# Two layers on eight cores: expert outputs scattered to token order by a number table, key sums two groups at a time

## The chip, the cores and the metric

One Trainium2 chip, all 8 of its NeuronCores. Each core runs the same program on its own batch row of 512 tokens by 256 features; nothing passes between cores. The metric is the device time of the slowest core, in microseconds (us).

## The reference

Two transformer layers in float32, T = 512, D = 256, each one normed input with a mixer and a feed-forward part beside each other:

```python
xn = layernorm(x)                       # layer zero
x  = x + mixer(xn) + moe(xn)
xn = layernorm(x)                       # layer one
x  = x + attention(xn) + routed_and_shared_ffn(xn)

# mixer: r, k, v, g and a decay w from xn and its neighbour tokens, 16 heads of K = 16
S = exp(w_t)[..., None] * S + k_t[..., None] * v_t[..., None, :]   # scan forward, and one backward
y_t = einsum('bhk,bhkv->bhv', r_t, S)                               # sum over the 16 keys
out = headnorm((y_f + y_b) * sigmoid(gate)) * ln_w + ln_b;  out = (out * g) @ Wo
# moe: the best 2 of 8 experts for each token, 704 hidden
y = W3[e] @ (silu(W1[e] @ x) * (W2[e] @ x));  out = sum_k score_k * y_k
```

## The kernel before

Layer zero has a head (norm, projections, routing), a long expert loop with the scans of the mixer woven into it, and an end that joins both. Layer one follows on the same engines.

**The expert loop.** Routing gives each of the 1,024 pairs of token and choice a slot in NJ = 15 jobs of 128 slots: 8 jobs are the first 128 slots of each expert, 7 more take what spills over (slots of jobs that nobody fills fetch nothing). The normed tokens (xn_tok, held in r's space) are scattered to slot order in scratch_xg by GpSimd (scatter_tokens, L486, eight indirect transfers of 128 rows); ScalarE's copy of r (L929) waits for them. Each job has two half steps s. TensorE's order in a step is written out: up(s) (L1101), the turn of a later job's tokens (turn_tokens, L1143), the down matmuls of the job before (L1134), the turn of the hidden product (turn_hidden, L1112), and at the steps in SUM_STEPS the key sums of one scan group (sum_keys, L1154). ScalarE makes the silu (L882) and copies hidden, tokens (L898) and outputs (copy_y, L904) out of PSUM. VectorE makes product(s) (L689) and, between the products, the scans.

**The scans.** 16 groups (c, q), each of VQ = 2 key indices over 128 partitions by 512 tokens. A group is three pieces: scan of one key forward and backward (L712, L714), the same of the other, then sum_ways (L719), outer of the next group (L699, k times v into kv) and weigh (L726, times r). fwd holds two groups' states in turn; scan(n) waits for the key sum of group n - 2. sum_keys(n) is two matmuls of 32 output columns into the rows of bank 7 that belong to its keys. The pieces are spread over the steps up to SCAN_STEPS = 28; the first half's y is gated (gate_y) after FIRST_HALF = 14.

**Queues.** SyncE (SP) issues in one hand-written order the token loads (load_tokens, L371), v rows for outer (load_values, L388), up and down weights of jobs 0 to 7 (L359, L364) and the stores of outputs to scratch_yg (store_y, L375); a wait of one holds all behind it. GpSimd fetches the weights of jobs 8 to 14 (gather_weights, L494, L499) and, when every output is stored, gathers them in token order with eight indirect transfers (gather_outputs, L510). Before a job's output buffer (ysb, two of them) is written again, copy_y waits for its store.

**The end of layer zero** ("the seam"). After the last scans come gate_y(1), centring and variance of heads (L744 to L751), Sqrt on ScalarE (L1000), norm_heads (L759), turn_back (L1167) and scale_back (L976), gate_heads (L764), mixer_out (L1173). VectorE adds it to x (residual, L770), then the two expert outputs of each token tile (combine, L787), takes statistics (L857, L778, L781), and GpSimd makes the power -0.5; layer one's norm_x (L1382) starts with it. Between these, layer one's first weight pieces are split into two f16 parts (high_ffn1 L968 on ScalarE, low_ffn1 L823 on VectorE); they are staged in v_rep, so their loads wait until the last outer is made.

The order in VectorE's end of layer zero:

```python
            low_ffn1(1)
            center_heads(1)
            variance_heads(1)
            ...
            low_ffn1(2)
            ...
            low_ffn1(3)
            residual()
```

## Time and profile before

| what | value |
|---|---|
| median of 3 runs | 395.31 us (394.13 to 398.04) |
| the profiled execution | 392.81 us; span of its slowest core (7) 391.1 us |
| TensorE busy | 338.8 us, 87% of the span |
| VectorE busy | 284.9 us, 73% |
| ScalarE busy | 152.5 us, 39% |
| GpSimd busy | 69.4 us, 18% |
| transfers | 53.80 MB, mean 138 GB/s |

The span runs from the first instruction of a core to its last, and the profiled execution has 1.7 us around it. The share of busy time is an average over a head, a loop, a seam and a second layer, each with another limit, so the rows below are read stage by stage. In a timeline row the first number is the start, the second the time from the first of the grouped instructions to the end of the last, and the bracket is how long the engine had been idle before and what released it.

### The profile page before, as it was taken

To read this page: it belongs to the slowest core of one execution; us is meant where nothing else is said; L and a number is where in the kernel's file an instruction comes from. 1 tells how busy PE (TensorE), PEld (TensorE's weight loads), DVE (VectorE), ACT (ScalarE), POOL (GpSimd) and SP (SyncE) were. 2 spreads that over 40 slices of the span, in tenths; PEclk is the share of its full clock that TensorE was granted. 3 is DMA by queue.
4 is the path that set the end of the run, shared out by engine and by line. 5 is a ranking of instruction groups with operands and counts; after the bars stand their busy time and mean duration, and the time that the engine had idled before them with its cause. 6 is when DMAs were issued, how large, how long until landed. Compare 5 with 4: busy or idle time off the path is not lost. (4 is left out here: it accounts for less than half of the span.)

```text
span 391.1 us, 5488 instructions; the slowest of 8 cores (385.2 to 391.1 us)
## 1 busy us (share of the span) xinstructions
PE 338.8 (87%) x1928; PEld 205.9 (53%) x1928; DVE 284.9 (73%) x453; ACT 152.5 (39%) x303; POOL 69.4 (18%) x75
## 2 busy tenths in 40 slices
PE   0795748999999988999999580899899999998996
PEld 0522213666666656666666360464444447776675
DVE  3899979999788996899994677499974342194112
ACT  1354443222222221222223540553775562547751
POOL 3372650000001220223510054310000000300000
PEclk9999887999999998999999956699999999999999
DMA  6997779899999999992007821000000000000001
GB/s 150 268 263 256 172 153 235 213 259 313 270 303 297 291 312 317 317 280 74 15 14 259 278 62 60 0 2 1 2 0 3 0 2 0 2 0 2 3 2 55
DMA packets 20860, 53.80 MB, mean 138 GB/s; under 512 B 7184, under 2 KB 11952, under 8 KB 19168
## 3 DMA queue, kind: packets, MB, share of 16 engines
q1 hardware_dynamic: 17616, 42.09, 39.2%
q0 software_dynamic: 2784, 11.02, 8.9%
q10 hardware_dynamic: 432, 0.34, 0.3%
q8 instruction: 16, 0.26, 0.3%
q14 instruction: 12, 0.10, 0.1%
HBM read 54.08 MB, written 6.03 MB: 154 GB/s over the span
## 5 line engine op out<-in xcount | busy, mean ns | idle before, releaser
L1101 PE MATMUL b_bank<-b_up_w,b_xgT 128*128 128x384 f32 (+2 forms) x300 | 80.6, 416 | 0.6 <-ACT b_xgT L898 0.6
L1101 PEld LDWEIGHTS b_bank<-b_up_w,b_xgT 128*128 128x128 f32 x300 | 52.6, 191 | 31.7 <-issue 13.5
L1134 PE MATMUL b_bank<-b_down_w,b_work 128*128 128x256 f32 x180 | 48.7, 400 | 1.2 <-ACT b_work L889 1.2
L1685 ACT ACTIVATE b_prob<-b_bank 128x384 f32<-128x384 f32 (+1 forms) x72 | 35.4, 542 | 14.5 <-PE b_bank L1867 14.3
L882 ACT ACTIVATE b_work<-b_bank 128x384 f32<-128x384 f32 (+1 forms) x30 | 13.9, 464 | 66.7 <-PE b_bank L1101 65.0
L712 DVE TENSOR_TENSOR_SCAN b_fwd<-consts,b_kv 128x512 f32<-128x512 f32 x32 | 38.8, 1213 | 0.0
L714 DVE TENSOR_TENSOR_SCAN b_bwd<-b_kv,consts 128x511 f32<-128x511 f32 x32 | 38.3, 1196 | 0.0
L1134 PEld LDWEIGHTS b_bank<-b_down_w,b_work 128*128 128x128 f32 x180 | 31.1, 192 | 10.3 <-issue 5.8
L1764 PE MATMUL b_bank<-b_xh,ffn 128*128 128x512 f16 x96 | 30.4, 379 | 0.0
L1863 PE MATMUL b_bank<-b_qT,b_kz 96*128 96x192 f16 (+4 forms) x128 | 27.3, 273 | 2.2 <-ACT b_prob L1685 2.0
L1019 PE MATMUL b_bank<-b_work 128*128 128x512 f16 x66 | 19.6, 455 | 10.9 <-ACT consts L929 7.5
L889 ACT ACTIVATE b_work<-b_bank 128x384 f32<-128x384 f32 x30 | 14.7, 490 | 25.6 <-PE b_bank L1112 17.6
L1867 PE MATMUL b_bank<-consts 128*128 128x128 bf16 (+1 forms) x128 | 23.9, 230 | 0.0
L689 DVE TENSOR_TENSOR b_work<-b_work,b_bank 128x384 f32<-128x384 f32 (+1 forms) x30 | 15.2, 507 | 11.8 <-ACT b_work L882 11.8
L494 POOL DMA_INDIRECT b_up_w<-in_ffn_up,b_weight_row x7 | 11.2, 1602 | 67.1 <-PE b_bank L1101 65.5
L1817 PE MATMUL b_bank<-ffn,b_hid 128*128 128x256 f32 x96 | 22.7, 382 | 0.0
L699 DVE TENSOR_TENSOR b_kv<-consts,b_v_rep 128x1024 f32<-128x1024 f32 x16 | 21.2, 1324 | 0.0
L1863 PEld LDWEIGHTS b_bank<-b_qT,b_kz 96*128 96x128 f16 x128 | 12.3, 97 | 16.4 <-ACT b_prob L1685 11.1
L1879 PE MATMUL b_bank<-b_prob,b_v 128*32 128x64 f32 (+5 forms) x352 | 20.1, 325 | 0.4 <-ACT b_prob L1685 0.2
L1557 DVE RECIPROCAL b_den<-b_bank 128x16 f32<-128x16 f32 x8 | 2.1, 258 | 24.4 <-PE b_bank L1893 24.4
L499 POOL DMA_INDIRECT b_down_w<-in_ffn_down,b_weight_row x7 | 10.2, 1462 | 53.6 <-PE b_bank L1134 53.6
L719 DVE TENSOR_TENSOR b_fwd<-b_fwd,b_bwd 128x1024 f32<-128x1024 f32 x16 | 19.5, 1220 | 0.2
(256 smaller groups left out, 563.5 us busy)
## 6 DMA issues: line engine op xcount, KB each, us to landing
b_up_w<-in_ffn_up SPq DMA_DIRECT2D x8, 1408.0 KB, 13.8
b_v_rep<-scratch_v SPq DMA_DIRECT2D x128, 64.0 KB
b_down_w<-in_ffn_down SPq DMA_DIRECT2D x8, 768.0 KB, 14.7
b_v_rep<-in_ffn_up SPq DMA_DIRECT2D x4, 768.0 KB, 5.3
b_xg<-scratch_xg SPq DMA_DIRECT2D x15, 128.0 KB
scratch_yg<-b_work SPq DMA_DIRECT2D x15, 128.0 KB
scratch_xg<-b_bwd SPq DMA_DIRECT2D x1, 1536.0 KB, 12.3
ffn<-in_ffn_down SPq DMA_DIRECT2D x1, 1536.0 KB
```

Of the source, the lines that this page charges most:

```text
L699: dve.tensor_tensor(kv[:, n % 2], k[:, c].rearrange("p (o t) -> p o t", o=1).broadcast_to([P, VQ, T]), v_rep[:, n % VR], ALU.mult).then_in ...
L712: dve.tensor_tensor_scan(fwd[:, n % 2, j, :], w[:, c, :], kv[:, n % 2, j, :], 0.0, ALU.mult, ALU.add).then_inc(scanned, 1)
L714: dve.tensor_tensor_scan(bwd[:, j, T - 2::-1], kv[:, n % 2, j, T - 1:0:-1], w[:, c, T - 1:0:-1], 0.0, ALU.add, ALU.mult).then_inc(scanned, 1)
L1019: ins = pe.matmul(ps, ww, vv, start=first and n == 0, stop=last and n == 2)
L1101: ins = pe.matmul(ps[:, to:to + size], xgT[:, j % 2, c], up_w[:, j % NW, c, first:first + size], start=c == 0, stop=c == C2 - 1)
L1134: ins = pe.matmul(bank[6][:, 0:D], hidT[0:size, j % 2, m], down_w[0:size, j % NW, m], start=m == 0, stop=m == HT0 - 1)
L1685: act.activation(prob[i % 2][:, heads[0]:heads[0] + len(heads), 0:width], src, ACT.Exp, scale=0.25).then_inc(s["exp_out"], 1)
L1764: ins = pe.matmul(ps, w, v, start=first and n == 0, stop=last and n == 2)
L1817: ins = pe.matmul(bank[4 + t // 2][:, t % 2 * D:t % 2 * D + D], hid[:, m, cols], down1[:, m], start=n == 0, stop=n == MT1 - 1)
L1863: pe.matmul(ps, kz[0:R6, h, i * P:(i + 1) * P], qT[0:R6, 2 * j + h // 2, start:start + width], start=True, stop=False)
L1867: ins = pe.matmul(ps[:, 0:masked], identb, mask[:, 0:masked], start=False, stop=True)
L1879: ins = pe.matmul(bank[2][32 * h:32 * h + 32, lo:hi], v1[:, i, h], prob[i % 2][:, h, lo - start:hi - start], start=i == 0, stop=hi == T an ...
```

## The change

- **Outputs to token order.** GpSimd scatters each token's number, 2 t + k, to its slot in a table in DRAM (scatter_ids, eight indirect transfers of 128 rows of 4 bytes; the table is filled first with a number out of range). ScalarE, in step 3, loads the table transposed to y_row [128, 15] (1,920 pieces of 4 bytes). After each job scatter_y(j) on GpSimd writes that job's output rows straight to their place in scratch_yt, and the eight gathers at the end become four plain loads on SP, each of both choices of 128 tokens.
- **Queues.** load_tokens from job 4 on is issued by ScalarE behind copy_xgT; store_y leaves SP. Weight fetches of jobs 8 to 14 alternate with scatter_y on GpSimd.
- **Weight pieces.** stage1 lies in unused columns of the work buffer, not in v_rep; loads go out at steps 20, 22, 25 and 27, and the pieces are made at steps 23, 26, 28 and 29.
- **Key sums.** The groups are ordered so that two successive ones have keys q and q + 4; sum_keys takes a pair, whose four matmuls go to the four row strips of bank 7 (one group's two go to two of them), and state has a third buffer, in work.
- **Head.** xn_tok lies in kv[:, 1] instead of r: the wait for the token scatters moves from ScalarE's copy of r to VectorE's outer(1). TensorE's wait for the last unit moves from before turn_tokens(0) to turn_hidden(0).
- **Seam.** Outputs are combined before the mixer's residual; statistics of all tiles together; the factor is a reciprocal on VectorE and a Sqrt on ScalarE; nine matmuls whose results are not used (spin) are put around turn_back and mixer_out.

The diff, cut to its core:

```diff
+        xg_dram = nc.dram_tensor("scratch_xg", [NJ * P, D], F32, kind="Internal").ap()
+        id_dram = nc.dram_tensor("scratch_id", [NJ * P, 1], U32, kind="Internal").ap()
+        yt_dram = nc.dram_tensor("scratch_yt", [2 * T, D], F32, kind="Internal").ap()
...
-        GROUPS = [(c, q) for c in range(C2) for q in range(K // VQ)]
+        GROUPS = [(c, q) for c in range(C2) for m in range(K // VQ // 2) for q in (m, m + K // VQ // 2)]
...
+        FW = 3
...
-        FFN1_STEPS = [SCAN_STEPS, SCAN_STEPS + 1]
+        FFN1_LOADS, FFN1_STEPS = [20, 22, 25, 27], [23, 26, 28, 29]
...
-        xn_tok = r.rearrange("p c t -> p (c t)").rearrange("p (t n) -> p t n", n=D)
+        xn_tok = kv[:, 1].rearrange("p j t -> p (j t)").rearrange("p (t n) -> p t n", n=D)
...
+        stage1 = work[:, used_work:used_work + 2 * MT1 * P].rearrange("p (s n) -> p s n", s=2)
...
+        state = [fwd[:, 0], fwd[:, 1], work[:, third:third + VQ * T].rearrange("p (j t) -> p j t", j=VQ)]
...
+            sp.wait_ge(zeroed, 11)
+            sp.dma_start(id_dram.rearrange("(p n) d -> p (n d)", n=NJ), y_row[:]).then_inc(xg_zeroed, 16)
...
-            def store_y(j):
-                sp.wait_ge(y_copied, j + 1)
-                sp.dma_start(yg_dram[j * P:(j + 1) * P, :], ysb[:, j % 2]).then_inc(y_stored[j % 2], 16)
...
-                if i == 0:
-                    sp.wait_ge(kv_made, NG)
...
-                j, odd = divmod(s + 7, 2)
-                if odd == 0 and 3 < j < NJ:
-                    load_tokens(j)
...
-                j, odd = divmod(s - 3, 2)
-                if odd == 0 and 0 <= j < NJ:
-                    store_y(j)
-                if s == step_of(3 * NG - 4) + 1:
-                    load_ffn1(0)
-                    load_ffn1(1)
+                if s in FFN1_LOADS:
+                    load_ffn1(FFN1_LOADS.index(s))
                 if s == 15:
                     sp.dma_start(keep["down1"], a["ffn1_down"]).then_inc(consts1_in, 16)
                 if s == SCAN_STEPS:
                     load_consts1()
-                if s in FFN1_STEPS:
-                    load_ffn1(2 + FFN1_STEPS.index(s))
+            sp.wait_ge(y_ps, NG // 2)
+            for n in range(2):
+                sp.wait_ge(y_stored[n], 16 * len(range(n, NJ, 2)))
+            for t in range(TT):
+                sp.dma_start(ysel[:, t].rearrange("p k d -> p (k d)"),
+                             yt_dram.rearrange("(t p k) d -> t p (k d)", p=P, k=2)[t]).then_inc(gathered[t], 16)
...
+            pool.memset(y_row[:].bitcast(F32), 1.0).then_inc(zeroed, 1)
...
+            def scatter_ids():
+                pool.wait_ge(zeroed, 13)
+                for n in range(2 * TT):
+                    pool.indirect_dma_start(out=id_dram, out_offset=bass.IndirectOffsetOnAxis(slot_id[:, n:n + 1], 0),
+                                            in_=ids[:, n:n + 1], in_offset=None).then_inc(ids_out, 16)
+
+            def fetch_up(j):
+                if not E0 <= j < NJ:
...
+            def fetch_down(j):
+                if not E0 <= j < NJ:
...
-            def gather_outputs():
-                pool.wait_ge(y_ps, NG)
-                for n in range(2):
-                    pool.wait_ge(y_stored[n], 16 * len(range(n, NJ, 2)))
-                for t in range(TT):
-                    for k in range(2):
-                        pool.indirect_dma_start(
-                            out=ysel[:, k, t], out_offset=None, in_=yg_dram,
-                            in_offset=bass.IndirectOffsetOnAxis(slot_id[:, k * TT + t:k * TT + t + 1], 0))\
-                            .then_inc(gathered[t], 16)
+            def scatter_y(j):
+                pool.wait_ge(y_copied, j + 1)
+                pool.wait_ge(y_row_in, 16)
+                pool.indirect_dma_start(
+                    out=yt_dram, out_offset=bass.IndirectOffsetOnAxis(y_row[:, j:j + 1], 0), in_=ysb[:, j % 2],
+                    in_offset=None, bounds_check=2 * T - 1, oob_is_err=False).then_inc(y_stored[j % 2], 16)
...
-            for j in range(E0, NJ):
-                gather_weights(j)
-            gather_outputs()
-
-            pool.wait_ge(var_made, 4)
-            pool.tensor_tensor(rstd[:, 0:TT - 1], var[:, 0:TT - 1], minus_half[:, 0:TT - 1], ALU.pow)
+            scatter_ids()
+            for j in range(NJ):
+                fetch_up(j + 4)
+                fetch_down(j + 3)
+                scatter_y(j)
...
+                if n == 1:
+                    dve.wait_ge(scattered, 16 * 2 * TT)
...
+                if n >= FW:
+                    dve.wait_ge(y_ps, (n - FW) // 2 + 1)
...
-                    dve.tensor_tensor_scan(fwd[:, n % 2, j, :], w[:, c, :], kv[:, n % 2, j, :], 0.0,
...
                 dve.wait_ge(unit_out, unit_end["r"] - 1 + c)
...
+                dve.tensor_tensor(state[n % FW], state[n % FW],
...
-
-                for t in range(TT):
-                    dve.wait_ge(wo_ps, t + 1)
-                    own.add(dve.tensor_tensor(x_tok[:, t], bank[t][:, 0:D], x_tok[:, t], ALU.add))
...
+            def residual(t):
+                dve.wait_ge(wo_ps, t + 1)
+                dve.wait_ge(combined, 2 * t + 2)
+                own.add(dve.tensor_tensor(x_tok[:, t], bank[t][:, 0:D], x_tok[:, t], ALU.add))
+                own.settle()
...
                     variance_heads(0)
                 if s == SCAN_STEPS:
                     gate_y(1)
-                    low_ffn1(0)
-            low_ffn1(1)
+                if s in FFN1_STEPS:
+                    low_ffn1(FFN1_STEPS.index(s))
             center_heads(1)
             variance_heads(1)
             head_factors()
             for c in range(C2):
                 norm_heads(c)
-            low_ffn1(2)
             for c in range(C2):
                 gate_heads(c)
-            low_ffn1(3)
-            residual()
             for t in range(TT):
                 combine(0, t)
                 combine(1, t)
-                dve.wait_ge(combined, 2 * t + 2)
+            for t in range(TT):
+                residual(t)
                 own.add(dve.bn_stats(stats[:, t], x_tok[:, t]))
-                if t == TT - 2:
-                    variances(range(TT - 1), 4 + NG)
-            variances(range(TT - 1, TT), 5 + NG)
+            own.settle()
+            own.add(dve.memset(holds_wait[:, 4 + NG:5 + NG], 0.0))
+            for t in range(TT):
+                own.add(dve.bn_aggr(mv[:, t], stats[:, t]))
+            own.settle()
+            own.add(dve.tensor_scalar(var[:], mv[:, :, 1], 1e-5, None, ALU.add))
+            own.settle()
+            dve.reciprocal(var[:], var[:]).then_inc(var_made, 1)
...
+            def load_more_tokens(j):
+                if j < NJ:
+                    act.wait_ge(xgT_ps, j - 2)
+                    act.dma_start(xg[:, j % 3], xg_dram[j * P:(j + 1) * P, :]).then_inc(xg_in[j % 3], 16)
...
-                if what == "r" and c == 0:
-                    act.wait_ge(scattered, 16 * 2 * TT)
...
+                    load_more_tokens(4)
...
+                    load_more_tokens((s + 3) // 2 + 3)
...
-                if s == STEPS:
-                    act.wait_ge(var_made, 3)
-                    act.activation(gn[:, 2], gn[:, 1], ACT.Sqrt, bias=eps[:, 0:1], scale=1.0 / K).then_inc(yt_out, 1)
-                    high_ffn1(2)
+                if s == 3:
+                    act.wait_ge(ids_out, 16 * 2 * TT)
+                    act.dma_start(y_row[:], id_dram.rearrange("(j p) d -> p (j d)", p=P),
+                                  allow_slow_non_contiguous=True).then_inc(y_row_in, 16)
+            act.wait_ge(var_made, 3)
+            act.activation(gn[:, 2], gn[:, 1], ACT.Sqrt, bias=eps[:, 0:1], scale=1.0 / K).then_inc(yt_out, 1)
             for c in range(C2):
                 scale_back(c)
-            high_ffn1(3)
+            act.wait_ge(var_made, 4)
+            act.activation(rstd[:], var[:], ACT.Sqrt)
...
+                if s == 0:
+                    pe.wait_ge(unit_out, NU)
...
-            def sum_keys(n):
-
-                c, q = GROUPS[n]
-                pe.wait_ge(weighed, n + 1)
-                if q == 0 and c:
-                    pe.wait_ge(y_made, c)
-                for j in range(VQ):
-                    rows, at = divmod(q + j * (K // VQ), 4)
-                    ins = pe.matmul(bank[7][32 * rows:32 * rows + 32], key_sum[:, KEPT - HC * at:KEPT - HC * at + 32],
-                                    fwd[:, n % 2, j], start=at == 0, stop=at == 3)
+            def sum_keys(pair):
+                pe.wait_ge(weighed, 2 * pair + 2)
+                if pair == NG // 4:
+                    pe.wait_ge(y_made, 1)
+                for n in (2 * pair, 2 * pair + 1):
+                    for j in range(VQ):
+                        rows, at = divmod(GROUPS[n][1] + j * (K // VQ), 4)
+                        ins = pe.matmul(bank[7][32 * rows:32 * rows + 32], key_sum[:, KEPT - HC * at:KEPT - HC * at + 32],
+                                        state[n % FW][:, j], start=at == 0, stop=at == 3)
                 ins.then_inc(y_ps, 1)
...
-            pe.wait_ge(unit_out, NU)
...
-                for n in range(NG - 1):
-                    if s == SUM_STEPS[n]:
-                        sum_keys(n)
+                for pair in range(NG // 2 - 1):
+                    if s == SUM_STEPS[2 * pair + 1]:
+                        sum_keys(pair)
+            def spin(ps, times):
+                for _ in range(times):
+                    pe.matmul(ps, ident[:], wo0[:].rearrange("p c n -> p (c n)"), start=True, stop=True)
+
+            pe.wait_ge(prod_made, STEPS)
+            spin(bank[0][:], 4)
             for c in range(C2):
                 turn_back(c)
-            pe.wait_ge(prod_made, STEPS)
             for c in range(C2):
                 mixer_out(c)
+            spin(bank[5][:], 3)
+            pe.wait_ge(combined, 2 * TT)
+            spin(bank[5][:], 2)
...
-            pool.tensor_tensor(rstd[:, last], var[:, last], minus_half[:, last], ALU.pow).then_inc(s["rstd_made"], 1)
...
-                    if t == TT - 1:
-                        dve.wait_ge(s["rstd_made"], 1)
```

## Rows read from the trace of the kernel before

**Rows 1.** Cores: span and mean granted TensorE clock of each core

```profile
core 2: 388.1 us, clock 0.951
...
core 5: 390.4 us, clock 0.951
...
core 7: 391.1 us, clock 0.952
```

**Rows 2.** Windows, core 7: stretch, us; busy us (instructions) by engine; PEclk; DMA share; GB/s

```profile
85.00:175.00 90.00, 87.84 (x385) 57.48 (x383) 80.37 (x84) 22.17 (x55) 12.07 (x9) 0.98 1.02 301
180.00:204.00 24.00, 24.00 (x111) 16.52 (x110) 23.60 (x25) 6.14 (x15) 6.42 (x3) 1.00 0.05 14
```

**Rows 3.** Timeline, TensorE, core 7: start, us, line, operation, [idle before <-releaser]

```profile
147.81 0.41 PE L1143 MATMUL b_bank<-ident,b_xg 128*128 128x128 f32 x2 [2.16 <-issue]
148.06 2.45 PE L1134 MATMUL b_bank<-b_down_w,b_work 128*128 128x256 f32 x6
...
209.65 1.05 PE L1154 MATMUL b_bank<-b_fwd,b_key_sum 128*32 128x512 f32 x4
...
281.62 1.06 PE L1879 MATMUL b_bank<-b_prob,b_v 128*32 128x512 f32 x8
```

**Rows 4.** Waits of VectorE, cores 7, 5, 2: us in all, count, longest

```profile
DVE b_work L689 <- ACT b_work L882: 11.8, 8, 3.7
...
DVE b_work L689 <- ACT b_work L882: 7.9, 7, 2.1
...
DVE b_work L689 <- ACT b_work L882: 5.8, 6, 1.9
```

**Rows 5.** Timeline, VectorE, core 7, 60 to 71 and 206 to 212 us

```profile
69.02 0.53 DVE L689 TENSOR_TENSOR b_work<-b_work,b_bank 128x384 f32<-128x384 f32 x1
...
207.12 1.22 DVE L726 TENSOR_TENSOR b_fwd<-b_fwd,consts 128x1024 f32<-128x1024 f32 x1
210.28 0.56 DVE L689 TENSOR_TENSOR b_work<-b_work,b_bank 128x384 f32<-128x384 f32 x1 [1.94 <-ACT b_work L882]
```

**Rows 6.** Timeline of the seam, core 7, 206 to 246 us: TensorE, ScalarE, SyncE's queue, GpSimd, VectorE

```profile
220.31 1.76 PE L1134 MATMUL b_bank<-b_down_w,b_work 128*128 128x256 f32 x6 [0.58 <-ACT b_work L889]
225.69 0.69 PE L1167 MATMUL b_bank<-ident,b_xnT 128*128 128x128 f32 x2 [3.62 <-DVE b_xnT L759]
...
225.60 0.36 ACT L904 ACTIVATE b_work<-b_bank 128x256 f32<-128x256 f32 x1
...
225.99 0.33 SPq L375 DMA_DIRECT2D scratch_yg<-b_work  x1
...
228.43 0.97 POOL L510 DMA_INDIRECT b_fwd<-scratch_yg,b_slot_id  x1 [30.90 <-DMA scratch_yg<-b_work]
...
229.88 1.76 DVE L823 TENSOR_TENSOR ffn<-b_v_rep,ffn 128x1536 f16<-128x1536 f32 x1 [0.68 <-ACT ffn L968]
233.30 0.42 DVE L770 TENSOR_TENSOR x_tok<-b_bank,x_tok 128x256 f32<-128x256 f32 x1 [1.66 <-PE b_bank L1173]
...
242.29 0.15 DVE L781 TENSOR_SCALAR var<-mv 128x1 f32<-128x1 f32 x1
244.16 1.86 DVE L1382 TENSOR_SCALAR b_xn<-x_tok,mv,rstd 128x256 f32<-128x256 f32 x4 [1.71 <-PEq L122]
```

**Rows 7.** Timeline, core 7, 50 to 60 and 100 to 104 us: ScalarE and GpSimd

```profile
57.53 1.09 ACT L929 ACTIVATE consts<-b_bank 128x512 f32<-128x512 f32 x2 [4.36 <-DMA scratch_xg<-consts,b_slot_id]
...
101.61 0.38 ACT L904 ACTIVATE b_work<-b_bank 128x256 f32<-128x256 f32 x1 [1.11 <-PE b_bank L1134]
...
53.02 1.19 POOL L486 DMA_INDIRECT scratch_xg<-consts,b_slot_id  x1 [0.27 <-issue]
```

**Rows 8.** DMA issues: tile, queue, count, KB each, median us from issue to landing

```profile
b_gate_b<-in_c_vecs SPq DMA_DIRECT2D x1, 1.0 KB, 3.8
```

**Rows 9.** Timeline, core 2, 214 to 245 us: TensorE and VectorE

```profile
216.16 1.76 PE L1134 MATMUL b_bank<-b_down_w,b_work 128*128 128x256 f32 x6 [0.58 <-ACT b_work L889]
...
241.21 1.86 DVE L1382 TENSOR_SCALAR b_xn<-x_tok,mv,rstd 128x256 f32<-128x256 f32 x4 [1.21 <-PEq L122]
```

54 lines of the change are left out of this document (24 added, 30 removed).

## The prediction

> **What bounds the kernel now.** I read the cores first, since the slowest of eight sets the time: core 7 is longest, cores 5 and 2 follow within 3 us [rows 1]. So a gain on core 7 alone is worth 0.7 us, and each term below is made for several cores.
>
> Second, the windows of the expert loop (steps 0 to 31). The reader is to see that from 85 to 175 us TensorE is busy 87.8 of 90 us, VectorE 80.4 of 90, and the DMA engines have a share of 1.02, at 301 GB/s; from 180 us on the DMA share is 0.05, since the last expert jobs fetch nothing [rows 2]. Three resources are nearly full at once, so time taken from one is a gain only until the next one binds.
>
> Third, TensorE and VectorE instruction by instruction. TensorE runs without a gap but for one: 2.16 us at 145.66 on core 7, before a turn of gathered tokens, named only "issue". I take it for the token load late in SP's queue; the six down matmuls behind it took 2.45 us, where the last six of the loop took 1.76, so the clock had fallen [rows 3, 6]. VectorE waited for the silu (so for TensorE) 11.8 us on core 7, 7.9 on core 5, 5.8 on core 2 [rows 4]; 1.94 us of core 7's lies after the last scan group [rows 5], and I take as much on the others. Up to that group VectorE thus has 9.9, 6.0 and 3.9 us of slack. This is the limit on whatever a faster TensorE can bring.
>
> Fourth, the seam between loop and layer one. The last down matmuls end at 220.31 + 1.76 = 222.07, the first xn of layer one starts at 244.16: 22.1 us in which no engine is near full [rows 6]. ScalarE copies the last expert output only at 225.60, SP stores it at 225.99, GpSimd starts eight gathers at 228.43; VectorE meanwhile does two FFN1 differences, then residual, combine and statistics from 233.30 to 242.44, paced by mixer_out and by the gathers; the block's end costs 1.72 more before 244.16.
>
> **The change part by part.**
>
> *Key sums of two groups.* Two matmuls of 32 output columns and 512 elements (four instructions) take 1.05 us; in layer one eight instructions of that shape, in four column strips, take 1.06 [rows 3]. So a pair's four matmuls should take about 1.06 instead of 2.10: 8 x 1.04 = 8.3 us of TensorE saved. From both sides: nothing if they run one after another, 8.3 if side by side; I take 8.3, from the row of just this shape. But VectorE's scans, sums and products are the same in number and length. The third state buffer costs nothing: between a pair's last weighing and the scan that needs a buffer back VectorE has a whole group to do, seven operations of about 1.2 us [rows 5], some 8 us.
>
> *FFN1 differences.* Two of four move into the loop (steps 23 and 26): 2 x 1.76 = 3.5 us on VectorE [rows 6], where it has next to no slack; ScalarE's halves are hidden there, as it is busy 22.2 of 90 us [rows 2]. Their loads start at step 20, when traffic is ending [rows 2].
>
> *Sum for the loop.* Last weighing on VectorE = before, minus slack, plus 3.5, plus 1.5 of waits that I leave standing (about one and a half times the mean of core 7's waits without the longest and the last [rows 4]): core 7 -9.9 + 5.0 = -4.9; core 5 -6.0 + 5.0 = -1.0; core 2 -3.9 + 5.0 = +1.1. The last key sum started 1.31 us after the weighing (208.34 to 209.65 [rows 3, 5]), held by up(28); TensorE will be waiting instead: -1.3 on each. A TensorE that idles before that sum may work behind it at the lower level, as at 148.06; 0 to 1.8 us, I take 0.5, since the wait should be about as short as 2 us. End of the loop: core 7 -5.7, core 5 -1.8, core 2 +0.3.
>
> *Head of the loop.* xn_tok moves out of r, so ScalarE's copy of r no longer waits 4.36 us for the scatters, and the token turn no longer waits for the last unit [rows 7]. TensorE starts about 4 us earlier. I cost this at nothing: product(0) at 69.02 ran straight behind a scan [rows 5], so VectorE decides there. The new wait of outer(1) for the scatters, over by 57.5, is past when outer(1) is due, six operations of 1.2 us ahead of that product, near 62.
>
> *Number table.* Eight more scatters on GpSimd: 8 x (1.19 + 0.27 between) = 11.7 us from about 55.4 (the last token scatter's end, 54.2, and one tensor operation) [rows 7], landed by about 70. ScalarE waits for them in step 3, about 83 between product(0) at 69.02 and copy_y(2) at 101.61, step 7 [rows 5, 7]: hidden. Then ScalarE loads the table, 1920 pieces of 4 bytes. Nearest row: gate_b, 256 such pieces, 3.8 us to landing [rows 8]. Between 3.8 us and 7.5 x 3.8 = 28.5; I take 12, as a good part of the 3.8 is no matter of pieces. The table must be in before scatter_y(0) lands, and copy_y(2) waits for that, at 101.61 before; so up to 16 us are hidden. The Trainium skill, "DMA: Bandwidth & Descriptors", Rules for kernel authors, says that a strided last dimension becomes one descriptor per element; by it the upper end would be the nearer one. No trace here has so large a strided load.
>
> *Queues.* Token loads leave SP for ScalarE's queue and outputs for GpSimd's; each issue on SP took 0.33 us [rows 6], and ScalarE has the gaps. This takes both out of the order behind up and down weights. It brings no bandwidth. The same page, "Issuing engines are not separate DMA queues", says that all run on the same 16 engines; the share of 1.02 agrees. Weight fetches of step j now stand behind scatter_y(j-1) on GpSimd, whose wait ends with copy_y(j-1), a step earlier: nothing.
>
> *The seam*, from E, the end of the last down. copy_y(14) is no longer behind the square root: E + 0.4. scatter_y(14): GpSimd's last token scatter took 1.19 and ScalarE went on 3.3 after its end (57.53) [rows 7]: landed at E + 5.0; the bounds are the store's 2.1 (226.32 to 228.43) and this 4.5. Then SP loads, 0.33 + 2.1: the first tile at E + 7.5, the others 0.4 apart. The other leg, through norm and gate, ends 0.68 before 229.88, at 229.20 = E + 7.1 [rows 6], so the two are even. From there the same VectorE instructions as before, 9.1 us, with no wait between: mixer_out needs four tiles by E + 12 only. E + 16.6; reciprocal and square root 0.4 (two of the kind of 0.15), block end 1.72: xn at E + 18.7. On core 7 this is 22.1 - 18.7 = 3.4 less, on core 2 (217.92 to 241.21) 23.3 - 18.7 = 4.6 less [rows 9]; for core 5 I take 3.4, too. The nine spin matmuls run on an idle TensorE: four in the gap of 3.62 before 225.69 [rows 6], where at 1.05 or less each (twice a key-sum matmul's share of [rows 3]) they end at worst 0.6 us late. The last two end about 4 us before layer one; the clock had fallen after 2.16 us already [rows 3], so I give layer one nothing.
>
> **Sum.** Core 7: 391.1 - 5.7 - 3.4 = 382.0; core 5: 390.4 - 1.8 - 3.4 = 385.2; core 2: 388.1 + 0.3 - 4.6 = 383.8. The longest is 385.2, which is 5.9 below the span; core 5's seam may give more, as its FFN1 differences stood in it. With 1.4 for that: -7.3. The profiled execution took 392.81 (span 391.1 and 1.7 around it) and lies 2.5 below the median of 395.31; against that median I forecast 388.0. The spread of terms (clock 0 to 1.8, seam 1.5 either way, pairing, waits) makes 384 to 391.
>
> **Rivals.**
>
> *TensorE decides, VectorE follows.* If VectorE's operations find their slack elsewhere, 8.3 + 4 us of TensorE come through, with the seam's 4: 395.3 - 16 = 379. For it: TensorE's 87.8 of 90. Against it: VectorE's slack of 3.9 us on core 2. Chance 0.13.
>
> *The change doesn't shorten it.* The DMA engines stay full, and a late weight stalls some core by the 5 us that core 7 lost (2.16 and the slow clock), or the scatter takes 4 us longer than my row and the seam stays: 391.5 to 396, say 393.5. For it: the share of 1.02. Chance 0.22.
>
> *Slower: the number table lands late.* At 28.5 us it lands at 108, scatter_y(0) at 113; copy_y(2) is 11 us late, ScalarE is in order, so silu and hidT stop behind it. Price about 9 us: 397. Each further us adds one; from 31 us on it is slower by over 1%. Chance 0.15, two thirds of it beyond that point: 400.
>
> **How the numbers follow.** Forecast 0.50. A measurement here can't tell less than about 1% from no change. Faster by over 1% (below 391.4): the forecast and the first rival, 0.63. Within 1%: the second and a third of the last, 0.27. Slower: 0.10. For 8 in 10 I leave out the slow tail beyond 397.5 and half of the first rival: 381.5 to 397.5; the likeliest case alone has 384 to 391.
>
> **What would show it.** Key sums: eight groups of eight instructions of 1.06 us. VectorE: its wait for silu down to about 2 us before the last weighing, on every core, and TensorE's gaps up. Seam: copy_y within 0.5 of the last down, first combine near E + 7.5, xn near E + 18.7. The table: no ScalarE wait before copy_y(2). I am wrong if VectorE still waits 4 us or more in the loop, if copy_y waits for a scatter, or if layer one itself changes length.

## The result, and the profile after

The changed kernel takes 417.12 us (median of 6 runs, 411.74 to 417.94), the kernel before 394.72 beside it: the ratio is 1.0525, with an interval of 1.0471 to 1.058. That is 5.3% slower; forecast were 388.0 us, with a range to 397.5. In the profiled execution cores 0 to 3 ran at a lower clock than the others, so what follows reads core 6 of the undisturbed half; medians are of all runs, the ratios leave disturbed runs out, and an experiment that kept too few has no ratio.

Cores of the changed kernel, as in [rows 1]:

```profile
core 5: 413.5 us, clock 0.937
core 6: 413.2 us, clock 0.930
core 7: 407.2 us, clock 0.937
```

First the place of the loss. On core 6, W is the end of the last weighing, E the end of the last down matmuls, xn the first xn of layer one (times from the timelines, us):

| core 6 | W | E - W | seam, E to xn | layer one | span |
|---|---|---|---|---|---|
| before | 204.00 | 13.73 | 23.12 | 146.8 | 387.7 |
| after | 236.38 | 15.36 | 14.96 | 146.5 | 413.2 |
| difference | +32.4 | +1.6 | -8.2 | -0.3 | +25.5 |

So layer one is not touched, the seam has gained even more than was forecast, and the expert loop has lost 32 us. VectorE was busy 139.64 us of core 6 between 60 us and W, and 137.86 before: it did not get more to do, it waited. Waits of VectorE, TensorE and ScalarE on core 6, 60 to 250 us (us in all, count, longest), as in [rows 4]:

```profile
DVE b_work L701 <- ACT b_work L888: 21.6, 4, 15.7
DVE b_kv L713 <- DMA b_v_rep<-scratch_v: 14.8, 1, 14.8
...
PE b_bank L1159 <- DMA b_xg<-scratch_xg: 17.3, 2, 16.2
PE b_bank L1159 <- ACT b_xgT L904: 15.6, 2, 15.1
...
ACT b_work L915 <- DMA scratch_yt<-b_work,b_y_row: 25.0, 3, 18.0
```

Two single waits of VectorE, 14.8 and 15.7 us, make 30.5 of the 32.4. TensorE shows the same two (16.2 and 15.1), ScalarE the second (18.0). The timeline of core 6 sets them in order:

```profile
56.03 1.71 POOL L497 DMA_INDIRECT scratch_id<-b_ids,b_slot_id  x1 [0.16 <-issue]
...
72.17 1.16 POOL L497 DMA_INDIRECT scratch_id<-b_ids,b_slot_id  x1 [0.30 <-issue]
...
88.13 0.69 PE L1159 MATMUL b_bank<-ident,b_xg 128*128 128x128 f32 x2 [16.17 <-DMA b_xg<-scratch_xg]
92.29 1.23 DVE L713 TENSOR_TENSOR b_kv<-consts,b_v_rep 128x1024 f32<-128x1024 f32 x1 [14.80 <-DMA b_v_rep<-scratch_v]
98.18 0.48 ACTq L1011 DMA_DIRECT2D b_y_row<-scratch_id  x1
129.93 1.00 POOL L524 DMA_INDIRECT scratch_yt<-b_work,b_y_row  x1 [56.59 <-DMA b_y_row<-scratch_id]
132.90 0.38 ACT L915 ACTIVATE b_work<-b_bank 128x256 f32<-128x256 f32 x1 [18.04 <-DMA scratch_yt<-b_work,b_y_row]
134.36 0.56 DVE L701 TENSOR_TENSOR b_work<-b_work,b_bank 128x384 f32<-128x384 f32 x1 [15.75 <-ACT b_work L888]
```

**The first stall** follows the eight scatters of 4-byte numbers, issued from 56.03 to 73.33 us. Tokens and repeated values, loads that have nothing to do with the table, come late: TensorE waits 16.17 us for the ones, VectorE 14.80 for the others. Windows of core 6 (columns as in [rows 2]), before and then after:

```profile
60.00:90.00 30.00, 28.75 (x122) 17.42 (x121) 29.97 (x30) 7.24 (x17) 0.00 (x0) 0.95 0.96 259
```

```profile
60.00:90.00 30.00, 12.11 (x47) 7.55 (x45) 17.49 (x18) 3.44 (x8) 11.55 (x6) 0.73 0.95 130
```

The DMA engines were as busy as before (0.95 against 0.96), and moved half as much: 130 GB/s against 259. Landing times of loads issued in that stretch (tile, queue, count, KB each, median us to landing), before and after:

```profile
b_up_w<-in_ffn_up SPq DMA_DIRECT2D x3, 1408.0 KB, 9.7
...
b_xg<-scratch_xg SPq DMA_DIRECT2D x4, 128.0 KB, 7.5
```

```profile
b_up_w<-in_ffn_up SPq DMA_DIRECT2D x1, 1408.0 KB, 25.1
...
b_xg<-scratch_xg SPq DMA_DIRECT2D x1, 128.0 KB, 25.2
```

**The second stall** is the table load. Step 3 was late by the first stall, so ScalarE issued it at 98.18 instead of the 83 of the forecast, and it took 30.9 us (issues, 55 to 135 us):

```profile
b_y_row<-scratch_id ACTq DMA_DIRECT2D x1, 7.5 KB, 30.9
```

It landed at 129; scatter_y(0) started at 129.93, copy_y(2) on ScalarE at 132.90 after an idle 18.04 us, and the silu and the product behind it in order.

**The seam** on core 6, by engine, answers to [rows 6]; the last lines of the loop's key sums and down matmuls stand first:

```profile
236.43 1.07 PE L1169 MATMUL b_bank<-b_work,b_key_sum 128*32 128x512 f32 x2 [4.51 <-DVE b_fwd L740]
...
238.29 2.93 PE L1150 MATMUL b_bank<-b_down_w,b_work 128*128 128x256 f32 x6
...
249.98 1.76 PE L1150 MATMUL b_bank<-b_down_w,b_work 128*128 128x256 f32 x6 [0.58 <-ACT b_work L895]
...
251.78 0.38 ACT L915 ACTIVATE b_work<-b_bank 128x256 f32<-128x256 f32 x1 [1.84 <-PE b_bank L1150]
...
252.93 0.98 POOL L524 DMA_INDIRECT scratch_yt<-b_work,b_y_row  x1 [4.30 <-ACT b_work L915]
...
255.11 1.96 SPq L441 DMA_DIRECT2D b_fwd<-scratch_yt  x4
...
258.14 4.03 DVE L790 SCALAR_TENSOR_TENSOR x_tok<-b_fwd,b_w_sel,x_tok 128x256 f32<-128x256 f32 x8
...
265.99 0.18 DVE L866 RECIPROCAL var<-var 128x4 f32<-128x4 f32 x1
266.70 1.59 DVE L1400 TENSOR_SCALAR b_xn<-x_tok,mv,rstd 128x256 f32<-128x256 f32 x4 [0.54 <-PEq L124]
```

E is 251.74: copy_y starts at E + 0.04, the loads go out at E + 3.4 (forecast E + 5.0), the first combine starts at E + 6.4 (E + 7.5), xn at E + 14.96 (E + 18.7).

### The profile page after: what moved, and what is told of

The parts are those of the page before. It is cut to its first block and busy times, and to the rows that moved or that the text cites. A ratio compares the mean times of both kernels' runs of the same rounds, so it can differ in the third digit from the quotient of the medians.

```text
span 416.2 us, 5562 instructions; the slowest of 8 cores (405.0 to 416.2 us)
## 1 busy us (share of the span) xinstructions
PE 360.9 (87%) x1946; PEld 219.0 (53%) x1946; DVE 283.0 (68%) x452; ACT 152.6 (37%) x304; POOL 88.3 (21%) x90
## 3 DMA queue, kind: packets, MB, share of 16 engines
q10 hardware_dynamic: 3952, 1.79, 2.3%
## 5 line engine op out<-in xcount | busy, mean ns | idle before, releaser
L1115 PE MATMUL b_bank<-b_up_w,b_xgT 128*128 128x384 f32 (+2 forms) x300 | 91.8, 460 | 0.8 <-ACT b_xgT L904 0.8
L1115 PEld LDWEIGHTS b_bank<-b_up_w,b_xgT 128*128 128x128 f32 x300 | 59.0, 214 | 30.8 <-issue 18.9
L1150 PE MATMUL b_bank<-b_down_w,b_work 128*128 128x256 f32 x180 | 56.1, 447 | 1.7 <-ACT b_work L895 1.7
L1150 PEld LDWEIGHTS b_bank<-b_down_w,b_work 128*128 128x128 f32 x180 | 35.7, 219 | 13.3 <-issue 7.0
L524 POOL DMA_INDIRECT scratch_yt<-b_work,b_y_row x15 | 18.3, 1222 | 94.3 <-DMA b_y_row<-scratch_id 50.4
L701 DVE TENSOR_TENSOR b_work<-b_work,b_bank 128x384 f32<-128x384 f32 (+1 forms) x30 | 15.3, 509 | 27.3 <-ACT b_work L888 27.3
L726 DVE TENSOR_TENSOR_SCAN b_fwd<-consts,b_kv 128x512 f32<-128x512 f32 x22 | 26.7, 1213 | 0.0
L713 DVE TENSOR_TENSOR b_kv<-consts,b_v_rep 128x1024 f32<-128x1024 f32 x16 | 19.5, 1219 | 10.1 <-DMA b_v_rep<-scratch_v 10.1
L1835 PE MATMUL b_bank<-ffn,b_hid 128*128 128x256 f32 x96 | 22.7, 382 | 0.0
L1159 PE MATMUL b_bank<-ident,b_xg 128*128 128x128 f32 x30 | 6.9, 318 | 16.8 <-ACT b_xgT L904 10.5
L1128 PE MATMUL b_bank<-ident,b_work 128*128 128x128 f32 x90 | 17.3, 306 | 3.7 <-DVE b_work L701 3.7
L1380 POOL TENSOR_TENSOR b_rs<-b_ss,minus_half 128x4 f32<-128x4 f32 x2 | 2.1, 1042 | 84.8 <-DVE b_ss L1405 84.8
## 6 DMA issues: line engine op xcount, KB each, us to landing
ffn<-in_ffn_down SPq DMA_DIRECT2D x1, 1536.0 KB, 13.9
b_xg<-scratch_xg ACTq DMA_DIRECT2D x11, 128.0 KB, 11.8
```

Of the source, the lines that this page charges most:

```text
L713: dve.tensor_tensor(kv[:, n % 2], k[:, c].rearrange("p (o t) -> p o t", o=1).broadcast_to([P, VQ, T]), v_rep[:, n % VR], ALU.mult).then_in ...
L726: dve.tensor_tensor_scan(state[n % FW][:, j, :], w[:, c, :], kv[:, n % 2, j, :], 0.0, ALU.mult, ALU.add).then_inc(scanned, 1)
L1115: ins = pe.matmul(ps[:, to:to + size], xgT[:, j % 2, c], up_w[:, j % NW, c, first:first + size], start=c == 0, stop=c == C2 - 1)
L1150: ins = pe.matmul(bank[6][:, 0:D], hidT[0:size, j % 2, m], down_w[0:size, j % NW, m], start=m == 0, stop=m == HT0 - 1)
L1835: ins = pe.matmul(bank[4 + t // 2][:, t % 2 * D:t % 2 * D + D], hid[:, m, cols], down1[:, m], start=n == 0, stop=n == MT1 - 1)
```

## Experiments: what of the table costs the time

Three readings of the first stall were open: that rows of 4 bytes disturb the other transfers; that any eight more indirect transfers from GpSimd do; and that it is the moved token loads and head, so not the table at all. The kernels of this part share their runs of the kernel before (393.45 us), but for the last one (396.60). None of them computes the right output: the row numbers are fixed, so that outputs land in wrong rows, and those of jobs 8 to 14 lie beyond the 1,024 rows and are not written.

**r1_fixed_numbers**: no table, so no fill, scatter or load of it; the row numbers come from the program, all else of the change stays.

```diff
-            pool.memset(y_row[:].bitcast(F32), 1.0).then_inc(zeroed, 1)
+            pool.iota(y_row[:], [[P, NJ]], base=0, channel_multiplier=1).then_inc(zeroed, 1)
...
-            scatter_ids()
...
-                if s == 3:
-                    act.wait_ge(ids_out, 16 * 2 * TT)
-                    act.dma_start(y_row[:], id_dram.rearrange("(j p) d -> p (j d)", p=P),
```

> The changed kernel without its number table: y_row is a fixed pattern (slot 128 j + p goes to row 128 j + p) made on GpSimd at the start; the eight scatters of 4-byte numbers, the fill and the load of the table are gone; so the outputs land in wrong rows, everything else is as in the changed kernel. Theory A (the 4-byte scatters slow all transfers from 56 to 88 us and the load of the table holds copy_y(2), two stalls of about 15 us): both stalls go, TensorE waits for no token tile over 3 us, about 380 to 386 us in all, below the kernel before. Theory C (the first stall comes from the moved token loads and queues, not from the numbers): the stall of 15 us near 72 to 88 us stays, only the second goes: about 399 us.

Measured: 391.92 us, ratio 0.9967 (0.993 to 1.0003). Windows of core 6:

```profile
60.00:90.00 30.00, 25.19 (x104) 16.88 (x104) 29.97 (x31) 5.52 (x13) 1.51 (x1) 0.89 0.83 225
```

Both stalls are gone, VectorE is busy 29.97 of 30 us again, and by the two ratios (1.0525 and 0.9967) about 22 us come back. So the moved loads and the new head aren't the cause. But the time is not the 380 to 386 us that were expected: the rest of the change is worth far less than the forecast's 1.8%.

**r2_ids_scatter_only**: r1 with the table filled and the eight 4-byte scatters issued; nobody loads the table or waits for it.

```diff
+            scatter_ids()
             for j in range(NJ):
```

> The run with fixed numbers, plus the fill of the table and the eight scatters of 4-byte numbers to it; nobody waits for them and nobody reads the table. Outputs land in wrong rows. Theory A: the first stall is back, weight packets of 11 KB take 1.1 to 1.4 us each from 60 to 75 us instead of 0.6, VectorE waits about 12 to 15 us for v rows: 395 to 400 us. Theory C: as the run with fixed numbers, within 2 us.

Measured: 405.26 us in its lowest run; no ratio. Windows, then waits, of core 6:

```profile
60.00:90.00 30.00, 13.24 (x52) 8.53 (x50) 18.17 (x18) 2.95 (x7) 7.56 (x5) 0.72 0.90 129
```

```profile
DVE b_kv L713 <- DMA b_v_rep<-scratch_v: 12.5, 1, 12.5
...
PE b_bank L1155 <- DMA b_xg<-scratch_xg: 13.6, 2, 12.8
```

The first stall is back, 12.5 of its 14.8 us, though no instruction waits for the scatters: 129 GB/s against r1's 225. Cores 1 and 7 show the same, 122 and 128 GB/s against 258 and 288. r2 has the table's fill, too, which r1 has not; r3 below has the fill without the scatters.

**r3_table_load_only**: r1 with a table that is filled with rows in order and loaded in step 3, without the scatters.

```diff
+            sp.dma_start(id_dram.rearrange("(p n) d -> p (n d)", n=NJ), y_num[:]).then_inc(xg_zeroed, 16)
...
                 if s == 3:
+                    act.wait_ge(xg_zeroed, 16 * 3)
+                    act.dma_start(y_row[:], id_dram.rearrange("(j p) d -> p (j d)", p=P),
```

> The run with fixed numbers, but these come from a table in DRAM that is filled by one plain transfer and loaded in step 3 as in the changed kernel, 1,920 pieces of 4 bytes; no scatters of numbers. Outputs land in wrong rows. Theory A: the load is issued near 83 us and lands 25 to 31 us later, copy_y(2) waits 8 to 15 us for a scatter of outputs, ScalarE stands: 390 to 398 us. Rival: the load is slow only because the first stall left a jam of weights behind it; then it lands within 15 us and the time is that of the fixed numbers.

Measured: 397.91 and 399.17 us in its two lowest runs; no ratio. Windows, then timeline, then issue (60 to 125 us), of core 6:

```profile
60.00:90.00 30.00, 24.45 (x100) 16.21 (x100) 29.97 (x31) 6.23 (x15) 0.00 (x0) 0.89 0.80 237
```

```profile
85.00 0.62 ACTq L1011 DMA_DIRECT2D b_y_row<-scratch_id  x1
...
115.83 0.38 ACT L915 ACTIVATE b_work<-b_bank 128x256 f32<-128x256 f32 x1 [14.14 <-DMA scratch_yt<-b_work,b_y_row]
```

```profile
b_y_row<-scratch_id ACTq DMA_DIRECT2D x1, 7.5 KB, 22.7
```

There is no first stall, so the fill is not its cause. The load alone holds copy_y(2) up by 14.14 us on this core: issued at 85.00 it lands at 107.7, and copy_y(2) starts 8 us later, not 5 as the forecast's rival had it. Both halves of the table cost time by themselves, and the first makes the second later.

**r4_wide_scatter**: r2 with rows of 512 bytes in place of 4, to the same slots of a wider table, which is not filled.

```diff
-        id_dram = nc.dram_tensor("scratch_id", [NJ * P, 1], U32, kind="Internal").ap()
+        id_dram = nc.dram_tensor("scratch_id", [NJ * P, P], F32, kind="Internal").ap()
...
-                                            in_=ids[:, n:n + 1], in_offset=None).then_inc(ids_out, 16)
+                                            in_=ident[:], in_offset=None).then_inc(ids_out, 16)
```

> The run with fixed numbers, plus eight indirect scatters at the place of the number scatters, to the same slots, of 512-byte rows (a constant tile) instead of 4 bytes. Outputs land in wrong rows. If it is the 4-byte size that slows the other transfers (theory A), this run is within 3 us of the fixed numbers, although it writes 128 times the bytes. If eight more indirect transfers of any size at that place do it (theory B), the first stall is back: 395 to 400 us.

Measured: 391.40 us, 0.9911 (0.9867 to 0.9956): no slower than r1, with 128 times the bytes. Windows of core 6:

```profile
60.00:90.00 30.00, 25.23 (x113) 17.05 (x112) 29.97 (x31) 6.19 (x15) 9.58 (x7) 0.94 0.96 286
```

**r12_rows_of_64**: the same with rows of 64 bytes.

```diff
-        id_dram = nc.dram_tensor("scratch_id", [NJ * P, P], F32, kind="Internal").ap()
+        id_dram = nc.dram_tensor("scratch_id", [NJ * P, K], F32, kind="Internal").ap()
...
-                                            in_=ident[:], in_offset=None).then_inc(ids_out, 16)
+                                            in_=ident[:, 0:K], in_offset=None).then_inc(ids_out, 16)
```

> The run with fixed numbers, plus eight indirect scatters at the place of the number scatters, of 64-byte rows of a constant tile. Outputs land in wrong rows. Rows of 4 bytes brought the stall back (399 to 405 us), rows of 512 bytes did not (391 us). If any row smaller than a full write of the memory slows the others, this has part of the stall: VectorE waits 3 to 12 us for v rows, 394 to 402 us. If only rows of a few bytes do, as fast as with fixed numbers, 388 to 393 us.

Measured: 388.64 and 390.19 us in its two lowest runs; no ratio. Windows of core 6:

```profile
60.00:90.00 30.00, 26.50 (x117) 17.98 (x116) 30.00 (x31) 7.10 (x17) 8.99 (x7) 0.94 1.01 282
```

Eight indirect transfers of the same 1,024 rows, issued in the same place, do no harm at 64 or 512 bytes a row (282 and 286 GB/s) and halve the rate at 4 (129). The number of transfers and GpSimd's issuing are excluded; the few bytes a row, or the closeness of the rows that comes with them, are what is left. The scatter's own packets cost nearly nothing: by the packet records of the changed kernel's trace (core 6, 60 to 70 us) one of 32 bytes, so eight rows, took 0.015 us, while a weight packet of 11 KB beside it took 1.24 to 1.38 us on the mean, against 0.62 to 0.65 before. The Trainium skill, "DMA: Bandwidth & Descriptors", Specifications, says that transfers below 512 bytes are done as read-modify-write. No run here shows that mechanism; the runs show a price at 4 bytes and none at 64, so here the measurement draws the line lower. Why a 4-byte write slows transfers to other places stays open: its rows also lie closer together (7.5 KB in all), and 4-byte rows set far apart were not tried. All eight cores scatter at once, so whether a core is slowed by its own writes or by its neighbours' is not shown either.

## Experiments: what the rest of the change is worth

**r5_numbers_in_rows** does the same work without the table: each token's number rides as a 257th column of its row (GpSimd rewrites the column between the scatters of first and second choices), and ScalarE copies it to y_row when the tokens are there.

```diff
+        xg_dram = nc.dram_tensor("scratch_xg", [NJ * P, D + 1], F32, kind="Internal").ap()
...
+                if k:
+                    pool.wait_ge(scattered, 16 * TT)
+                    pool.iota(numbers, [[2 * P, TT]], base=-2047, channel_multiplier=2,
...
-                        in_=xn_tok[:, t], in_offset=None).then_inc(scattered, 16)
+                        in_=rows[:, t], in_offset=None).then_inc(scattered, 16)
...
+                act.activation(y_row[:, j:j + 1], xg[:, j % 3, D:D + 1], ACT.Copy, bias=2048.0).then_inc(y_row_in, 1)
```

> The changed kernel with the token's number carried in the row itself: the token tile gets a 257th column that holds the number (less 2048; unused slots read zero), the scatter of tokens takes it along, each token load of 128 rows brings it back, and ScalarE turns that column into y_row for its job. No table, no scatters of 4 bytes, no load of 1,920 pieces. Nothing is left out. If the number table was the whole of what separated the changed kernel from the run with fixed numbers, this is within 3 us of that run: 389 to 394 us. If writing real rows (part of each job's slots unused) costs or saves more than fixed rows, it differs by over 3 us.

Measured: 395.01 us, 1.0001 (0.9964 to 1.0038; kernel before 394.66). The two stalls are gone, and there is no gain. Its interval overlaps with r1's. product(0) starts at 70.5 us in the median of the cores, 69.3 in r1; GpSimd now waits for the first half of the token scatters before it rewrites the column, but that this is the reason is not shown.

**r6_third_output**: r5 with three ysb buffers. The reason was a wait that r1 shows on core 7 (waits of ScalarE, 60 to 212 us; then a scatter and a copy_y in the timeline):

```profile
ACT b_work L912 <- DMA scratch_yt<-b_work,b_y_row: 17.1, 3, 8.5
```

```profile
139.66 1.97 POOL L522 DMA_INDIRECT scratch_yt<-b_work,b_y_row  x1 [0.27 <-issue]
...
164.60 0.38 ACT L912 ACTIVATE b_work<-b_bank 128x256 f32<-128x256 f32 x1 [8.46 <-DMA scratch_yt<-b_work,b_y_row]
```

The scatter of outputs was issued at 139.66 behind two weight fetches of GpSimd, and the copy that needs its buffer back went only at 164.60.

```diff
-        ysb = carve(4 * GATE + 2 * HT0 * P, 2 * D, "p (i n) -> p i n", i=2)
+        YB = 3
+        ysb = sb("ysb", [P, YB, D])
```

> The run with numbers in rows, with three output buffers in place of two. Theory: in the run with fixed numbers ScalarE still waits 15 to 20 us in all before copy_y for the scatter of outputs two jobs earlier, because that scatter lies behind 2.2 MB of fetched weights in GpSimd's queue; with a buffer more these waits go, VectorE's waits for silu at jobs 7 to 9 go with them: last weighing 3 to 6 us earlier on cores 5, 6 and 7, 384 to 388 us. Rival: the weights themselves are as late, so the wait only moves to them: 389 to 393 us.

Measured: 393.58 us, 0.9963 (0.9922 to 1.0004). ScalarE's wait for the scatter is gone, and W is 209.2 in the median of the cores against 211.7 in r5. The step in time is within the intervals, and not the 384 to 388 us that were expected.

**r7_single_sums**: r6 with the key sums one group at a time, as before the change.

```diff
-            def sum_keys(pair):
-                pe.wait_ge(weighed, 2 * pair + 2)
...
+            def sum_keys(n):
+                pe.wait_ge(weighed, n + 1)
```

> The run with three output buffers, with key sums of one group at a time again (two matmuls each, 16 sums), same order of groups and three state buffers. The prediction's theory (VectorE decides in the loop, 8.3 us of TensorE saved are worth little): 0 to 3 us slower than the run with three output buffers, and VectorE's waits for silu grow by that. Rival (TensorE decides): 7 to 9 us slower.

Measured: 390.85 us, 0.9885 (0.984 to 0.993): the fastest version, below both kernels. The last key sum on core 6, first in r6, then in r7:

```profile
206.35 1.07 PE L1165 MATMUL b_bank<-b_work,b_key_sum 128*32 128x512 f32 x2 [4.50 <-DVE b_fwd L738]
```

```profile
211.93 1.05 PE L1164 MATMUL b_bank<-b_fwd,b_key_sum 128*32 128x512 f32 x4 [2.16 <-DVE b_fwd L738]
```

Both expectations (0 to 3 or 7 to 9 us slower) missed. A pair waits for two weighings, so TensorE is idle 4.50 us ahead of it, 2.16 with one. E - W is 13.9 to 15.1 us in r6 and 12.48 on seven of r7's eight cores; W is earlier in r6 by 1.4 (medians 209.2 and 210.6), so E is about the same (223.7 and 223.5). Pairs bring nothing; that they lose 0.8% is what the two ratios say, but their intervals overlap a little, and the E of the profiled executions does not show it.

**r11_last_pair_split**: r6 with only the last two groups summed singly.

```diff
+            SUMS = [(n, n + 1) for n in range(0, NG - 2, 2)] + [(NG - 2,)]
```

> The run with three output buffers (key sums of pairs), but with the last two groups summed one at a time. Theory: the pairs made that run slower than single sums because TensorE then idles 4.5 us before the last sum and the clock falls, so the last down matmuls take up to twice as long (14.6 us from the last weighing to the end of the last down matmuls, 12.5 with single sums); with the last pair split the wait falls to near 2 to 3 us and that stretch to 12.5 to 13.5: 1 to 2 us faster than with all pairs. Rival: the pairs lose inside the loop, in late weights and tokens: no change.

Measured: 390.79 us, 0.9913 (0.9867 to 0.9959; kernel before 395.04, as for r9 and r10). It lies between r6 and r7 and can't be told from either. E - W still is 14.2 to 15.5 on seven cores, so a single last sum alone does not bring r7's 12.48: TensorE is idle 3.1 to 3.6 us ahead of it, not 2.16.

**r8_no_spin**: r6 without the nine spin matmuls.

```diff
-            spin(bank[0][:], 4)
...
-            spin(bank[5][:], 3)
-            pe.wait_ge(combined, 2 * TT)
-            spin(bank[5][:], 2)
```

> The run with three output buffers, without the nine matmuls whose results are not used. The prediction's theory: they give nothing; same time within 1 us, seam as long. Rival: they keep TensorE's granted clock up from the last down to layer one, and without them mixer_out and layer one's first matmuls run at half clock: 2 to 5 us slower.

Measured: 393.91 us, 0.9959 (0.9913 to 1.0004), r6's time. They cost and bring nothing, although they act on the clock: on core 6 mixer_out takes 3.72 us at a granted clock of 1.00 in r6, and 5.37 here, where the clock is 0.62 from 224.8 to 232.85. The combine runs beside mixer_out and ends no earlier, so nothing waits for it.

**r9_ffn1_late**: r7 with two FFN1 pieces back in the seam.

```diff
-        FFN1_LOADS, FFN1_STEPS = [20, 22, 25, 27], [23, 26, 28, 29]
+        FFN1_LOADS, FFN1_STEPS = [20, 22, 28, 29], [28, 29]
...
+            low_ffn1(2)
             for c in range(C2):
                 gate_heads(c)
+            low_ffn1(3)
```

> The run with single key sums, with the FFN1 weight pieces where the kernel before had them: two after the last scans (steps 28 and 29), one behind norm_heads, one behind gate_heads, none inside the loop; staging stays in the work buffer. The prediction's term: two pieces inside the loop cost VectorE 3.5 us there. If VectorE sets the end of the loop, the last weighing is 3 to 4 us earlier and the seam 2 to 4 us longer: even, within 1 us. Rival (TensorE sets the end of the loop with single sums): the loop is as long, only the seam grows: 2 to 4 us slower.

Measured: 395.19 us, 1.0005 (0.9962 to 1.0048). Timeline of VectorE, core 6 (E = 221.89):

```profile
234.37 1.76 DVE L824 TENSOR_TENSOR ffn<-b_work,ffn 128x1536 f16<-128x1536 f32 x1 [5.45 <-ACT ffn L979]
236.04 4.03 DVE L788 SCALAR_TENSOR_TENSOR x_tok<-b_fwd,b_w_sel,x_tok 128x256 f32<-128x256 f32 x8
...
244.59 1.59 DVE L1399 TENSOR_SCALAR b_xn<-x_tok,mv,rstd 128x256 f32<-128x256 f32 x4 [0.54 <-PEq L123]
```

VectorE stands 5.45 us for a piece whose weights come late, with the combine behind it in order: their load is issued at 226.02, behind SP's loads for layer one (216.57 to 225.98). By medians of the cores, W is 206.7 (r7: 210.6), the seam 21.4 (15.3), E - W 13.73 (12.48): two FFN1 pieces in the loop cost 3.9 us there and save 6.1 in the seam. That is neither the even result expected nor a loop of the same length, the rival. The place of the pieces, with their loads, is the part of the change that pays. On core 6 the wait of 5.45 us is most of the 7.7 by which the seam is longer than r7's; pieces in the seam with earlier loads were not tried.

**r10_head_order**: r7 with GpSimd's last low_mixed ahead of scatter_tokens(1).

```diff
-                if i in (2, 3):
-                    scatter_tokens(i - 2)
+                if i == 2:
+                    scatter_tokens(0)
+            scatter_tokens(1)
```

> The run with single key sums, with GpSimd's last subtraction for the projections ahead of the second half of the token scatters. In that run GpSimd waits 4.8 us for the first half to land (it rewrites the number column) and TensorE's last units wait 7 to 8 us behind it. Theory: up(0) starts 2 to 4 us earlier, and as TensorE runs without a gap from there with single sums, the loop ends that much earlier: 2 to 3 us faster. Rival (VectorE decides): product(0) earlier, last weighing the same, no change.

Measured: 395.83 us, 1.0025 (0.9956 to 1.0094): a miss. The last token scatter ends at 62.93 on core 0 (61.26 in r7), and product(0) comes 3.8 us later there, and 5.4 and 3.8 on cores 4 and 7, the two longest of the run. First product, core 0 (71.92 in r7):

```profile
75.71 0.56 DVE L700 TENSOR_TENSOR b_work<-b_work,b_bank 128x384 f32<-128x384 f32 x1 [3.34 <-ACT b_work L887]
```

## Why the prediction was wrong

**The step that failed** is *Number table*: "Eight more scatters on GpSimd: 8 x (1.19 + 0.27 between) = 11.7 us ... landed by about 70", "hidden". It priced the instructions, which took 17.3 us, and what waits for them. It put at nothing, without a row for it, what the 4-byte writes do to every other transfer: 259 to 130 GB/s over 30 us, a first stall of 14.8 us on core 6. r1, r2 and r3 show that it is the scatters, r4 and r12 that it is rows of a few bytes (or their closeness). The forecast had a full DMA share in view and no row of before that loaded it with such writes. Two of its own signs of being wrong were met: VectorE waited over 4 us in the loop, and copy_y waited for a scatter.

**The load's term** was too small as well: 12 us taken, bounds 3.8 and 28.5; measured 30.9 on core 6 of the changed kernel (11.1 to 32.3 over the cores) and 22.7 on the same core of r3 (11.8 to 23.6). And a load of 12 us would not have been hidden: on core 7 of r3 it took 11.8 and landed at 96.5, yet copy_y(2) started only at 108.87 after an idle 7.48 us, since 12 us passed from the landing to the end of the output scatter, where the forecast had 5. The Trainium skill, "DMA: Bandwidth & Descriptors", Rules for kernel authors, says that a strided last dimension becomes one descriptor per element. The profile agrees: ScalarE's queue (q10) has 3,952 packets in the changed kernel and 2,016 in r7, which has no table, for 1,920 pieces.

**The rival "the number table lands late"** (0.15) named the second stall in its place, copy_y(2) with silu and hidT behind it. Its price of 9 us for a landing at 108 was for a load issued in time; it landed at 129, since the first stall had delayed its issue, and the wait was 18.04. Without the first stall r3 shows 14.14 for a landing at 107.7, and its two lowest runs lie 6 to 7 us above r1, near that price. What the rival lacked is the first stall.

**The sum without the table** fails too, and r1 shows by how much. End of the loop, forecast against r1: core 7 -5.7, measured +1.5 (E 223.54 against 222.07); core 5 -1.8, measured +7.0; core 2 +0.3, measured +8.6. The step is "minus slack, plus 3.5, plus 1.5 of waits": the pairing's gain never reached VectorE. On core 6, up to W, VectorE was idle 9.1 us in r1 and 6.1 before, so it got back none of its slack, and was busy 4.4 longer, most of it the FFN1 pieces. Waits on core 6 of r1, 60 to 212 us:

```profile
ACT b_work L912 <- DMA scratch_yt<-b_work,b_y_row: 17.3, 4, 7.9
...
DVE b_work L698 <- issue: 3.2, 1, 3.2
...
DVE b_work L698 <- ACT b_work L885: 3.1, 4, 1.1
...
DVE ffn L823 <- ACT ffn L974: 2.4, 1, 2.4
```

ScalarE stands for the output scatters ahead of copy_y (3.0 us for the stores before), and VectorE ahead of products and of one FFN1 piece, whose half on ScalarE the forecast had as hidden. r6 takes the waits ahead of copy_y away (W 2.5 earlier); the others are read from the waits of r1 only.

**The terms that held.** Inside the loop eight instructions of a pair take 1.06 to 1.16 us, as forecast from [rows 3]; the size was right, its value was not. The 3.5 us for the FFN1 pieces in the loop measured 3.9 (r9 against r7). The head cost about nothing: product(0) started at 67.10 on core 6, 68.81 before, though in the median of the cores at 69.9 against 68.3. Layer one kept its length, the spin matmuls brought nothing.

**The seam** went the forecast's way and further: 15.0 instead of 18.7. The output's scatter landed sooner (loads at E + 3.4, not E + 5.0), VectorE took 7.9 from the first combine up to the reciprocal instead of 9.1, and from the reciprocal's end to xn, with the Sqrt inside, 0.54 instead of 1.72 [rows 6].

The forecast of a TensorE idle "as short as 2 us" ahead of the last sum was for a single group; a pair makes it 4.5, and E - W 14.1 to 15.4 instead of the 12.9 that follow from the forecast's -1.3 and +0.5. The clock's term was in the right place and too small: after 4.51 us idle the granted clock was 0.50, its lower level, from 236.4 to 241.3, so the last pair took 1.94 us (236.43 to 238.37) and the six down matmuls behind it 2.93 (at 238.29), where the loop's last six took 1.76. With 2.16 us idle r7 loses none of this on seven cores (the six take 1.56), so the forecast's reading, that the clock falls behind a gap of 2.16 us [rows 3], holds on one of r7's eight cores.

## What to carry to other kernels

Price a small scatter by what it does to the transfers beside it, not by its bytes: look for a stretch where the DMA share stays and the GB/s fall. A number that belongs to a row can travel in the row, which here took away both the scatter and the strided load. And a saving on an engine that shares its limit with two others is worth nothing until a run shows it: the pairs saved some 7 us of TensorE and no time, while moving 3.9 us of VectorE's work out of a seam with late loads saved 6.1.

## What the runs showed of the hardware that was not expected

1,024 scattered writes of 4 bytes a core (4 KB), on all eight cores at once, held a core's other transfers at about half their rate for some 30 us, at the same DMA share (130 against 259 GB/s, share 0.95 against 0.96); the same writes at 64 bytes and at 512 bytes did not (282 and 286 GB/s). A load of 7.5 KB in 1,920 pieces took 22.7 us on core 6 of r3 and 30.9 in the changed kernel, over all cores of both 11.1 to 32.3. And a scatter of 128 output rows, issued on GpSimd behind two weight fetches, gave its buffer back only 24.9 us after its issue (139.66 to 164.60).
